# Eight adjacency buffers, one buffer per float16 part, and the output sum on VectorE in a masked-attention kernel

### What is the reference?

```python
adj = jnp.maximum(adjacency_matrix, jnp.eye(n, dtype=adjacency_matrix.dtype))
keys = jnp.einsum('nj,hjk->hnk', node_matrix, Wks)
queries = jnp.einsum('nj,hjk->hnk', node_matrix, Wqs)
values = jnp.einsum('nj,hjk->hnk', node_matrix, Wvs)
atts = jnp.einsum('hqk,hmk->hqm', queries, keys) / key_dim ** 0.5
atts = atts - 1e+16 * (1.0 - adj)[None, :, :]
atts = jax.nn.softmax(atts, axis=-1)
att_out = jnp.einsum('hqm,hmk,hko->qo', atts, values, Wo)
x = _layernorm(x + att_out, axis=-1)
```

### What does the change do?

- The adjacency quarters get one buffer and one semaphore each for both blocks (eight instead of four). A load waits for the quarter of the same place in the round before; the loads are spread over the transposes of four rows.
- Each float16 part has one buffer instead of two, so ScalarE's copy of a row waits for both transposes of the same piece of the row before.
- The outputs are scaled by the inverse sums and added to the total by one VectorE instruction per block; ScalarE's scaling and GpSimd's addition are gone. The normalised rows go to a tile of their own, laid over the first adjacency buffer; the next total is loaded once the normalisation is done.
- The exponential of a row's second half is one instruction of 2048 columns instead of two of 1024.
- The bfloat16 low parts have a ring of 2 instead of 4 and are made one step later; o_sb has one buffer. In the projections the bfloat16 values share the float16 values' buffers (that part of the diff is not shown).

```diff
...
-        self.stage = [sb(f"stage{k}", [P, N // PARTS]) for k in range(PARTS)]
+        self.stage = [[sb(f"stage{b}{k}", [P, N // PARTS]) for k in range(PARTS)] for b in range(QB)]
-        self.adj_in = [sem(f"adj_in{k}") for k in range(PARTS)]
+        self.adj_in = [[sem(f"adj_in{b}{k}") for k in range(PARTS)] for b in range(QB)]
...
-    before = PARTS * (QB * n + b - 1) + k + 1
-    if due(before):
-        sp.wait_ge(sh.part_made, before)
+    if due(n):
+        sp.wait_ge(sh.part_made, PARTS * (QB * (n - 1) + b) + (k + 1))
-    part = sh.stage[0].shape[1]
-    sp.dma_start(sh.stage[k][:], adj_rows[g, b, :, k * part:(k + 1) * part]).then_inc(sh.adj_in[k], 16)
+    part = sh.stage[b][k].shape[1]
+    sp.dma_start(sh.stage[b][k][:], adj_rows[g, b, :, k * part:(k + 1) * part]).then_inc(sh.adj_in[b][k], 16)
...
-    part = sh.stage[0].shape[1]
+    part = sh.stage[b][k].shape[1]
-    pool.wait_ge(sh.adj_in[k], 16 * (QB * n + b + 1))
+    pool.wait_ge(sh.adj_in[b][k], 16 * n + 16)
     if due(n):
-    nc.gpsimd.tensor_scalar(sh.mask[b][:, k * part:(k + 1) * part], sh.stage[k][:], -1.0, -BIG,
+    nc.gpsimd.tensor_scalar(sh.mask[b][:, k * part:(k + 1) * part], sh.stage[b][k][:], -1.0, -BIG,
...
-    LOW_LAG = TURN_LAG + 2
+    LOW_LAG = TURN_LAG + 3
...
-        part = [[sb(f"part{s}{e}", [P, HALF], F16) for e in range(2)] for s in range(2)]
+        part = [sb(f"part{s}", [P, HALF], F16) for s in range(2)]
-        low = [sb(f"low_w{s}", [P, 2, G], BF16) for s in range(RING)]
+        low = [sb(f"low_w{s}", [P, 2, G], BF16) for s in range(LOW_RING)]
-        sums = sb("sums", [P, ROWS, 4])
+        sums = sb("sums", [P, ROWS, 3])
-        o_sb = [sb(f"o_sb{h}", [P, G]) for h in range(2)]
-        y_sb = [sb(f"y_sb{h}", [P, QB, O]) for h in range(2)]
+        o_sb = sb("o_sb", [P, G])
+        result = sh.stage[0][0][:, 0:QB * O].rearrange("p (b o) -> p b o", b=QB)
...
-                                       part[s][u % 2][:, k * PIECE:(k + 1) * PIECE]).then_inc(f_in[b][k], 16)
+                                       part[s][:, k * PIECE:(k + 1) * PIECE]).then_inc(f_in[b][k], 16)
...
+                def last_row_loads(n):
+                    if n % 2 == 1:
+                        next_adj(0, n // 2)
+                def first_row_loads(n):
+                    if n % 2 == 1:
+                        next_adj(0, 2 + n // 2)
                 def second_row_loads(n):
-                    if n == 3:
-                        next_adj(1, 0)
+                    if n > 0:
+                        next_adj(1, n - 1)
                 def third_row_loads(n):
-                    if n > 0:
-                        next_adj(1, n)
+                    if n == 0:
+                        next_adj(1, 3)
                     if n == 2:
...
-                    turn_row(i - 1, 3)
-                next_adj(0, 0)
-                next_adj(0, 1)
-                turn_row(i, 0)
-                next_adj(0, 2)
-                next_adj(0, 3)
+                    turn_row(i - 1, 3, last_row_loads)
+                else:
+                    next_adj(0, 0)
+                    next_adj(0, 1)
+                turn_row(i, 0, first_row_loads)
                 if new_v:
...
-                    nc.gpsimd.tensor_tensor(part[1][u % 2][:, cols], row_f[u % 2][:, cols], part[0][u % 2][:, cols],
+                    nc.gpsimd.tensor_tensor(part[1][:, cols], row_f[u % 2][:, cols], part[0][:, cols],
-            def load_total(m, g, before):
-                if due(m):
+            def load_total(m, g, before, normed_before=False):
+                if normed_before:
+                    pool.wait_ge(normed, m - NORMED)
+                    pool.sem_inc(sh.pool_held, 1)
+                elif due(m):
-            def add_y(m, h):
-                if h == 0:
-                    pool.wait_ge(total_in, 16 * m + 16)
-                pool.wait_ge(y_scaled[h], QB * m + QB)
-                if h == 1:
-                    pool.wait_ge(summed, 2 * m + 1)
-                nc.gpsimd.tensor_tensor(total[:], total[:], y_sb[h][:], ALU.add).then_inc(summed, 1)
...
+                pool.wait_ge(stored, 16 * m)
+                pool.sem_inc(sh.pool_held, 1)
                 for b in range(QB):
-                    last = nc.gpsimd.tensor_scalar(total[:, b, :], total[:, b, :], mean_var[:, b, 0:1],
+                    last = nc.gpsimd.tensor_scalar(result[:, b, :], total[:, b, :], mean_var[:, b, 0:1],
-                pool.dma_start(tiles(out)[g], total[:]).then_inc(stored, 16)
+                pool.dma_start(tiles(out)[g], result).then_inc(stored, 16)
...
-                    if not norming:
-                        load_total(i - 1, g, before)
+                    if norming:
+                        normalise(i - 2, g - 1)
+                    load_total(i - 1, g, before, normed_before=norming)
                 if scoring:
-                if norming:
-                    normalise(i - 2, g - 1)
-                    load_total(i - 1, g, before)
-                if not first:
-                    add_y(i - 1, 0)
                 if masks:
...
-                if not first:
-                    add_y(i - 1, 1)
-                    if keep:
-                        store_total(i - 1, g)
+                if not first and keep:
+                    store_total(i - 1, g)
...
-                if j % (TILES // 2) == 0:
-                    pe.wait_ge(t_done, 2 * (ROWS * r) + (2 * (QB * h + 1) + j // (TILES // 2) + 1))
+                if j == 0:
+                    pe.wait_ge(t_done, ROWS * r + QB * (h + 1))
                 if due(RT * r + t + 1 - T_RING):
...
                 for k in range(2):
-                    last = nc.tensor.matmul(ps_oy[h][:, 0, :], vb_sb[h][:, 2 * j + k, :], low[t % RING][:, k, :],
+                    last = nc.tensor.matmul(ps_oy[h][:, 0, :], vb_sb[h][:, 2 * j + k, :], low[t % LOW_RING][:, k, :],
...
-                        pe.wait_ge(y_scaled[h], QB * r)
+                        pe.wait_ge(summed, 2 * r + (h - 1))
                 if n % F_PIECE == 0:
...
                 for b in range(QB):
-                    last = nc.tensor.matmul(ps_oy[h][:, b, :], o_sb[h][:, b * P:(b + 1) * P], wo_sb[:, h, :],
+                    last = nc.tensor.matmul(ps_oy[h][:, b, :], o_sb[:, b * P:(b + 1) * P], wo_sb[:, h, :],
...
-            def exp_t(r, u, k):
-                tile = row_t[u][:, k * PIECE:(k + 1) * PIECE]
-                nc.scalar.activation(tile, tile, ACT.Exp, bias=nmax[:, u:u + 1], scale=-1.0,
-                                     accum_out=sums[:, u, k + 2:k + 3]).then_inc(t_done, 1)
+            def exp_t(r, u):
+                nc.scalar.activation(row_t[u][:], row_t[u][:], ACT.Exp, bias=nmax[:, u:u + 1], scale=-1.0,
+                                     accum_out=sums[:, u, 2:3]).then_inc(t_done, 1)
-                h, b = u // QB, u % QB
-                if due(2 * r + h):
-                    act.wait_ge(f_in[b][k], 32 * (2 * r + h))
+                before = (u - 1) % ROWS
+                if due(r) or u > 0:
+                    act.wait_ge(f_in[before % QB][k], 32 * (2 * (r - (u == 0)) + (before // QB + 1)))
-                nc.scalar.copy(part[0][u % 2][:, cols], row_f[u % 2][:, cols]).then_inc(first_done, 1)
+                nc.scalar.copy(part[0][:, cols], row_f[u % 2][:, cols]).then_inc(first_done, 1)
...
+                if due(2 * r + h):
+                    act.wait_ge(y_made, 2 * r + h)
-                nc.scalar.activation(o_sb[h][:], ps_oy[h][:, 0, :], ACT.Copy,
+                nc.scalar.activation(o_sb[:], ps_oy[h][:, 0, :], ACT.Copy,
-            def scale_y(r, h):
-                act.wait_ge(inv_done, 2 * r + (h + 1))
-                if due(r):
-                    act.wait_ge(summed, 2 * r + (h - 1))
-                act.wait_ge(y_made, 2 * r + (h + 1))
-                for b in range(QB):
-                    nc.scalar.activation(y_sb[h][:, b, :], ps_oy[h][:, b, :], ACT.Copy,
-                                         scale=rinv[:, QB * h + b:QB * h + b + 1]).then_inc(y_scaled[h], 1)
...
                         if at == 4:
-                            exp_t(r, u, 0)
-                        if at == 6:
-                            exp_t(r, u, 1)
+                            exp_t(r, u)
-                    r, t = behind(i, s, OUT_LAG + 3)
-                    if r is not None and t % HEAD == 0:
-                        scale_y(r, t // HEAD)
-                    if s == 8 and norming:
+                    if s == 5 and norming:
...
-                if due(RT * r + t + 1 - RING):
-                    dve.wait_ge(low_used, RT * r + (t + 1 - RING))
-                nc.vector.tensor_tensor(low[t % RING][:], ps_t[t % T_RING][:], high[t % RING][:].bitcast(F32),
+                if due(RT * r + t + 1 - LOW_RING):
+                    dve.wait_ge(low_used, RT * r + (t + 1 - LOW_RING))
+                nc.vector.tensor_tensor(low[t % LOW_RING][:], ps_t[t % T_RING][:], high[t % RING][:].bitcast(F32),
```

(41 more changed lines are left out.)

### What does the profiler show before the change?

One profiled execution on the slowest core, in us unless ns is written; L12 is line 12 of the kernel. 1 busy time (PEld: TensorE's weight loads), 2 busy tenths in 40 slices (PEclk: granted clock), 3 DMA queues, 4 the chain that ended last, 5 costly groups with the idle time before them and its releaser, 6 DMA issues.

```text
span 3074.7 us, 76698 instructions
## 1 busy us (share of the span) xinstructions
PE 2756.5 (90%) x19430; PEld 2106.0 (68%) x19430; DVE 2199.5 (72%) x6108; ACT 2519.0 (82%) x4198; POOL 1588.3 (52%) x1074
## 2 busy tenths in 40 slices
PE   7975878787878899999999899999998989999997
PEld 4433656565666677777777677777776767766776
DVE  4434656565667678888888688888887777777775
ACT  3544767676777789999999799999998899998897
POOL 0004666665666545555555355555554455555554
PEclk8987989898989999999999899999999999999999
DMA  5898989898989998888888988888889878777775
GB/s 161 285 357 217 229 214 216 220 231 204 233 219 236 227 216 183 182 180 181 181 181 193 228 184 183 181 181 181 184 181 235 184 158 174 153 159 157 173 153 105
DMA packets 1242316, 607.26 MB, mean 198 GB/s; under 512 B 1106336, under 2 KB 1172896, under 8 KB 1236384
## 3 DMA queue, kind: packets, MB, share of 16 engines
q1 hardware_dynamic: 1226272, 535.49, 78.6%
q0 software_dynamic: 16000, 71.31, 7.0%
HBM read 237.50 MB, written 96.47 MB: 109 GB/s over the span
## 4 chain that ended last, share of the span: by engine, by line
PE 53%; SPq 10%; issue 9%; DMA 7%; POOL 6%; ACT 4%; DVE 2%; POOLq 0%; DVEq 0%; ACTq 0%
PE ps_s L855 11%; PE ps_s L860 11%; PE ps_oy L909 9%; PE ps_t L876 9%; SPq L660 8%; PE ps_oy L885 5%; PE ps_oy L894 5%; PE ps_oy L918 3%; DMA stage<-in_adj_dram 3%; POOL part L755 2%; ACT part L969 1%; DMA total<-y_scr 1%; ACT row_f L954 1%; DMA out_dram<-total 1%; POOL total L782 1%
## 5 line engine op out<-in xcount | busy, mean ns | idle before, releaser
L755 POOL TENSOR_TENSOR part<-row_f,part 128x1024 f16<-128x1024 f32 x512 | 1091.4, 2141 | 597.9 <-ACT part L969 596.6
L855 PE MATMUL ps_s<-k_sb,q_sb 128*128 128x512 f32 x2048 | 1013.0, 495 | 244.5 <-DVE ext L1056 194.6
L1056 DVE CUSTOM_DVE_ANT_0 row_f<-ps_s,mask 128x512 f32<-128x512 f32 x1024 | 697.2, 685 | 332.5 <-POOL part L755 189.3
L1076 DVE TENSOR_TENSOR low_w<-ps_t,high_w 128x512 bf16<-128x512 f32 x1024 | 705.3, 689 | 182.2 <-ACT high_w L977 171.6
L1056 DVE CUSTOM_DVE_ANT_0 row_t<-ps_s,mask 128x512 f32<-128x512 f32 x1024 | 691.6, 687 | 184.6 <-PE ps_s L860 165.4
L860 PE MATMUL ps_s<-kx_sb,qx_sb 128*128 128x256 bf16 x4096 | 817.4, 282 | 0.0
L909 PE MATMUL ps_oy<-turned,vf_sb 128*128 128x256 f16 x4096 | 789.3, 275 | 16.2 <-DMA turned<-part 16.1
L977 ACT CAST high_w<-ps_t 128x512 fp32r<-128x512 f32 x1024 | 593.1, 579 | 185.5 <-PE ps_t L876 184.7
L954 ACT ACTIVATE row_f<-row_f,nmax 128x1024 f32<-128x1024 f32 x512 | 589.4, 1151 | 181.7 <-DVE nmax L1068 181.5
L876 PE MATMUL ps_t<-ident,row_t 128*128 128x128 f32 x4096 | 625.3, 276 | 0.0
L855 PEld LDWEIGHTS ps_s<-k_sb,q_sb 128*128 128x128 f32 x2048 | 395.5, 193 | 320.6 <-DVE ext L1056 245.2
(11 more groups left out here) (78 smaller groups left out, 1604.0 us busy)
## 6 DMA issues: line engine op xcount, KB each, us to landing
mask<-mask_scr SPq DMA_DIRECT2D x192, 512.0 KB, 4.3
stage<-in_adj_dram SPq DMA_DIRECT2D x128, 512.0 KB, 5.4
mask_scr<-mask POOLq DMA_DIRECT2D x32, 1024.0 KB, 4.7
turned<-part SPq DMA_TRANSPOSE x1024, 3.3
y_scr<-total POOLq DMA_DIRECT2D x48, 256.0 KB, 4.7
total<-y_scr POOLq DMA_DIRECT2D x48, 256.0 KB, 4.1
q_scr<-high SPq DMA_DIRECT2D x32, 256.0 KB, 2.3
q_sb<-q_scr SPq DMA_DIRECT2D x128, 64.0 KB, 4.3
```

The source lines that it names most:

```text
L755: nc.gpsimd.tensor_tensor(part[1][u % 2][:, cols], row_f[u % 2][:, cols], part[0][u % 2][:, cols], ALU.subtract).then_inc(second_done, 1)
L855: nc.tensor.matmul(ps_s[s % S_RING][:], q_sb[h][:, b * P:(b + 1) * P], k_sb[:, c * S_W:(c + 1) * S_W], start=True, stop=False)
L1056: nc.vector.tensor_tensor_reduce(row[:, at * S_W:(at + 1) * S_W], ps_s[m % S_RING][:], mask[b][:, c * S_W:(c + 1) * S_W], 1.0, 3e38, ALU.a ...
L1076: nc.vector.tensor_tensor(low[t % RING][:], ps_t[t % T_RING][:], high[t % RING][:].bitcast(F32), ALU.subtract).then_inc(low_done, 1)
```

### How fast was the old version?

| | |
|---|---|
| time, median of 3 runs | 3080.23 us (3075.33 to 3080.71) |
| profiled execution | 3076.28 us, its span 3074.7 us |
| mean granted TensorE clock | 0.959 of full speed |
| busy: TensorE / VectorE / ScalarE / GpSimd | 2756.5 / 2199.5 / 2519.0 / 1588.3 us |
| chain that ended last | TensorE 53%, SyncE's queue 10%, issue 9%, DMA 7%, GpSimd 6% |
| turned<-part, transposes | 1024, 3.3 us from issue to landing (median) |
| stage<-in_adj_dram, loads | 128 of 512 KB, 5.4 us |

### Did it help?

New time over old: 1.1026, so slower.

The change made the kernel slower: 3388.05 us median (3375.26 to 3410.65, 4 runs) against 3077.78 us (3063.39 to 3080.71, 4 runs), a ratio of 1.1026, interval 1.0957 to 1.1096. The profiled execution took 3410.65 us, its span is 3409.1 us.

What follows compares the result with a forecast made beforehand. It took TensorE to bound the middle rounds and DMA the mask rounds once their wait went. 3080 - 56 (mask rounds) - 45 (last pair) = 2979 us, plus a few us for single part buffers: 2984 us, 8 in 10 between 2930 and 3050.

Steps and rivals of the forecast that it cites:

- Some 33 rounds stay as they are: Middle rounds, 39.0 us each: TensorE is busy 399 of 400 us, so nothing there can gain; no change forecast.
- a few us: Loss allowed for the single float16 part buffers, taking the summed 2979 us to 2984 us.
- the forecast's own way to slower: All 64 rounds: single part buffers delay ScalarE's copies 0.6 us a row, 154 us in all, 3138 us; slower had chance 0.10.
- The loop of one row: Middle row of 9.8 us: copies, GpSimd's work, issue in turn and 3.3 us to landing nearly fill it.
- The adjacency wait: Mask rounds: eight buffers remove GpSimd's 98.5 us wait and VectorE's behind it; 51.0 to 47 us a round, 56 us gained.
- The last pair: Last 14 rounds, with normalisation: result tile and moved adds cut 43.9 to 40 us a round, 55 us, reduced to 45 us.
- VectorE's room: VectorE, busy 334 of 400 us in the middle, was said to have room for the adds, about 1.5 us a round.

### Why was the prediction wrong?

The forecast was 2984 us; the kernel took 3388 us. The main cause is that two parts of the change make ScalarE late, and TensorE, which was busy 399 of 400 us in the middle, ends up waiting behind it: with one buffer per float16 part alone the kernel before took 3202.2 us, with the second half's exponential in one instruction alone 3198.0 us, and with both undone (and the adjacency buffers back to four) the changed kernel took 3075.9 us, the time of before. A middle round below is one that neither makes masks nor normalises outputs; o_sb is ScalarE's copy of a head's output, which TensorE multiplies by Wo.

- **"Some 33 rounds stay as they are", said of the middle, is the step that failed.** It read that TensorE was full, so that nothing there could gain, and took from it that nothing there could be lost. These rounds grew from 39.1 to 46.9 us, 218 us of the 310. A full TensorE says that the other engines are just in time, not that they have room: in one middle round o_sb was ready 0.14 us before the multiplication by Wo started.
- **The undivided exponential had no term.** It saves ScalarE's time (2.00 us instead of twice 1.15 us), but engines work in order, and what stands behind it comes later. ScalarE reached o_sb 0.86 us later after the exponential's start, and TensorE waited about 1.1 us for it, twice a round: middle rounds of 42.0 us, 2.9 us longer. With o_sb issued ahead of the exponential they were 40.5 us, and the whole loss was 1.7% instead of 4.0%. So about half is the late o_sb. The other half stays with the long instruction; that it comes from the other copies behind it is argued, not shown (VectorE waited 67.7 us for them in 400 us instead of 24.8 us).
- **The single part buffers were put at "a few us", and the forecast's own way to slower named their real size.** That way assumed 2.4 us for each of the 64 rounds, 154 us; alone they cost 2.2 us of a middle round, nothing clear of the scatter in the rounds with masks (51.2 us instead of 51.1), and 130 us in all. The loop of one row was said to be nearly full by the median of 3.3 us to landing. That median hid the transposes that follow a 512 KB mask load: in the round read they land 4.3 to 4.9 us after issue, and the next row's copy waited 1.8 us for them.
- **The two together cost more than their sum.** In the middle the rest of the change alone gives 40.2 us; the exponential on top of it adds 2.2 us, the single part buffers 3.5 us, both 6.7 us. With both, TensorE's wait passes 2 us, and its granted clock falls from 1.00 to 0.94 over the middle stretch, with four matmuls of 1.13 us taking 2.07 us. No run separated the clock, but the stretches from 1200 to 1600 us allow an estimate: TensorE's busy time for one round's 296 matmuls was 39.2 us with neither, 39.6 us with the exponential, 40.2 us with the part buffers and 42.5 us with both (361.69 x 296 / 2519). That is 1.9 us above the sum of the two, so the slower matmuls would be enough for the extra 1.0 us.
- **The adjacency wait was read rightly, but its worth was not there.** GpSimd's wait for the quarters fell from 98.5 to 7.9 us between 425 and 1050 us, and VectorE's wait behind it, 127.4 us, went. But at the same instruction GpSimd's wait for VectorE to be done with the old mask rose from 22.7 to 98.9 us: an earlier load cannot make the mask earlier than that. The forecast had 47 us for these rounds; they grew from 51.1 to 52.6 us, and with the exponential divided again (eight buffers kept) they were 50.5 us. With four buffers and all the rest of the change but the two costly parts they were 49.1 us. So a gain of 2 us a round came without the eight buffers, at a DMA share of 0.96, about 47 us of transfers a round. What eight buffers bring beside two part buffers stays open and was not tried; the change gave up the one to make room for the other.
- **The last pair was over-estimated.** The forecast was about 40 us a round from 43.9 us; with the whole change it was 47.8 us, and without the two costly parts 43.3 us. GpSimd's wait for the store did go (15.8 us in the 400 us from 2400 us), but that was not what set the round: TensorE's matmuls still waited for o_sb, 17.3 us in these 400 us instead of 15.8 us, with two table loads of 1.28 us on ScalarE in such a round in both kernels.
- **VectorE's room was real and still had a price.** It had the 0.87 us for the additions of a head, but they stand ahead of the row's nmax, the bound that ScalarE's exponential needs. The rounds of the middle took 1.1 us longer with all that is left of the change; the addition's own part of this was not isolated.

### What carries over to other kernels?

In a pipeline of in-order engines, ask of each merged or moved instruction what stands behind it on its engine and how long before its use that is ready now; here a saving of ScalarE time became 125 us lost, and over half of that came back when a copy that used to be ready 0.14 us before its use was put ahead of the long instruction. When a buffer is given up to pay for another, add up the loop it closes with the slowest landing among its transfers, not the median, above all where a large load shares the queue. When a wait is to be removed, look which other wait of the same instruction ends next: here the adjacency's 98.5 us gave way to 98.9 us for the old mask. An engine at 100% marks the place where delays of the others come back nearly in full: with the single part buffers alone ScalarE waited about 2.4 us in a middle round, and the round grew by 2.2 us.

### What was not expected of the hardware?

- A transpose of one piece landed 3.0 to 3.1 us after issue when alone and 4.3 to 4.9 us behind a 512 KB load.
- One exponential over 2048 columns took 2.00 us, two over 1024 took 1.15 us each; from these an estimate of the fixed share of one is about 0.3 us (2 x 1.15 - 2.00).
- With TensorE waits of about 1.1 us twice a round the granted clock of the middle stretch was 1.00; with waits of 2.25 us and others around them it was 0.94, and 0.58 in one stretch of 4 us.
